# A two-layer graph network: first layer's experts scatter finished rows, and the second layer's sums start from them

### Which function is being tuned?

```python
...
xn = ln(x)
# h = keep the 32 largest of each row of xn @ W_neigh; neigh = segment_sum(h[src], dst) / max(deg, 1)
x = x + (xn @ W_self + neigh) + linear_attention_block_0(xn)
# each row goes to one of 32 experts, 256 -> 64 -> 256
x = x + relu(relu(ln(x) @ W1[e] + b1[e]) @ W2[e] + b2[e])
xn = ln(x)
# with a self loop per node, dinv = rsqrt(deg + 1):
# agg[n] = sum over edges into n, and n itself, of xn[src] * dinv[src] * dinv[n]
x = x + (agg @ W.T + b) + linear_attention_1(xn)
# each row goes to one of 8 experts, 256 -> 1024 -> 256, with a capacity, scaled by its gate probability
x = x + experts_1(ln(x))
```

### Which lines change?

The raw rows (x with their norm scale, offset and row number beside them, 260 values) are scattered to the slots. In a turn ScalarE norms the rows of a half for the transposes. After the experts, VectorE adds the result to x in the slot layout, takes the statistics, and makes the scaled table row beside the new row; dinv travels in the column that holds the gate probability in the second layer. GpSimd scatters both, 2 KB a row, by row number; an empty slot gets a number out of bounds and is dropped. The second layer gathers its table rows from that array with doubled indices, and reads back the rows x and the start of its sums. Rows have three input buffers and finished rows four. In the pair loop each half of the one-hots is made by four operations with a scalar per partition and no longer by one with broadcast operands.

```diff
-        table = [dr("table0", [NP, D]), dr("table1", [NP, D])]
-        slots = [dr("slots0", [NB0 * P, D]), dr("slots1", [XB1, XW])]
-        yslots = dr("yslots0", [NB0 * P, D])
+        table0 = dr("table0", [NP, D])
+        both = dr("both", [N, 2 * D])
+        table = [table0, both.rearrange("n (a f) -> (n a) f", a=2)]
+        slots = [dr("slots0", [NB0 * P, XW]), dr("slots1", [XB1, XW])]
...
+        x_home = [ring[:, W_SET:W_SET + X_SET], ring[:, W_SET + X_SET:W_SET + 2 * X_SET], TE[:, 0:X_SET]]
+
+        def xb0(q, h):
+            return x_home[q % 3][:, h * Q0 * XW:(h + 1) * Q0 * XW].rearrange("p (s f) -> p s f", s=Q0)
+
...
+        BOTH = Q0 * 2 * D
+        o1 = W_SET + 2 * X_SET
+        both0 = [b.rearrange("p (s f) -> p s f", s=Q0) for b in [ring[:, o1 + u * BOTH:o1 + (u + 1) * BOTH] for u in range(3)]
+                 + [acc[:, W_SET:W_SET + BOTH]]]
...
+                    for u in range(4):
+                        sp.wait_ge(e_sent[u], 16 * Q0 * ((2 * TURNS + 3 - u) // 4))
                     for c in range(NC):
-                        sp.wait_ge(S["rows_scaled"], c + 1)
-                        sp.dma_start(table[1][c * CN:(c + 1) * CN, :].rearrange("(j p) f -> p j f", p=P), a3[:, c * CT:(c + 1) * CT, 0:D]).then_inc(S["a_table_stored"], 16)
+                        n = CT - 1 if c == NC - 1 else CT
+                        sp.dma_start(X[:, c * CT:c * CT + n, 0:D], both[c * CN:c * CN + n * P, D:2 * D].rearrange("(j p) f -> p j f", p=P)).then_inc(x_in[c], 16)
+                    sp.dma_start(X[0:TAIL, NT - 1, 0:D], both[(NT - 1) * P:N, D:2 * D]).then_inc(x_in[NC - 1], 16)
+                    sp.wait_ge(S["sums_cleared"], 1)
+                    for c in range(NC):
+                        n = CT - 1 if c == NC - 1 else CT
+                        sp.dma_start(a3[:, c * CT:c * CT + n, 0:D], both[c * CN:c * CN + n * P, 0:D].rearrange("(j p) f -> p j f", p=P)).then_inc(S["sums_begun"], 16)
+                    sp.dma_start(a3[0:TAIL, NT - 1, 0:D], both[(NT - 1) * P:N, 0:D]).then_inc(S["sums_begun"], 16)
...
+                    def load_rows(q):
+                        for h in range(2):
+                            sp.dma_start(xb0(q, h), slots[0][q * (TURN0 * P) + h * (Q0 * P):q * (TURN0 * P) + (h + 1) * (Q0 * P), :].rearrange("(s p) f -> p s f", p=P)).then_inc(ex_in[q % 3][h], 16)
+
+                    def load_experts(q):
+                        for h in range(2):
+                            for s in range(Q0):
+                                b = q * TURN0 + h * Q0 + s
+                                e = sp.value_load(ebi[0:1, b:b + 1], min_val=0, max_val=E0 - 1)
+                                sp.dma_start(wb0(q % 2, h)[:, s, :], a["ew"][bass.ds(e, 1), :, :].rearrange("e p f -> p (e f)")).then_inc(e_in[q % 2][h], 16)
+
+                    sp.wait_ge(S["blocks_named"], 1)
                     sp.wait_ge(S["scattered"], 16 * NT)
-                    sp.wait_ge(S["blocks_named"], 1)
-
...
+                    load_rows(0)
+                    load_experts(0)
+                    load_rows(1)
+                    load_experts(1)
+                    for q in range(TURNS - 2):
+                        sp.wait_ge(S["e_rows"], 2 * q)
+                        load_rows(q + 2)
+                        sp.wait_ge(S["e_y_in_psum"], 2 * q + 3)
+                        load_experts(q + 2)
...
-                    gp.wait_ge(S["a_table_stored"], 16 * NC + 16)
+                    for u in range(4):
+                        gp.wait_ge(e_sent[u], 16 * Q0 * ((2 * TURNS + 3 - u) // 4))
+                    gp.wait_ge(S["src_doubled"], 1)
...
-                    for h in range(2):
-                        gp.wait_ge(e_put[h], 16 * (NB0 // TURN0) + 16)
-                    for t in range(NT):
-                        gp.indirect_dma_start(YB[:, t, :], None, yslots, bass.IndirectOffsetOnAxis(ap=gidx[:, t:t + 1], axis=0)).then_inc(back[t // CT], 16)
+                    gp.tensor_tensor(src[:], src[:], src[:], ALU.add).then_inc(S["src_doubled"], 1)
+                    for u in range(2 * TURNS):
+                        gp.wait_ge(S["e_rows"], u + 1)
+                        for k in range(Q0):
+                            gp.indirect_dma_start(both, bass.IndirectOffsetOnAxis(ap=eidx[:, u % 4, k:k + 1], axis=0), both0[u % 4][:, k, :], None,
+                                                  bounds_check=N - 1, oob_is_err=False).then_inc(e_sent[u % 4], 16)
...
+                    def row_root(c):
+                        ac.wait_ge(S["stat"], 2 * NC + c + 1)
+                        ac.activation(sd2[:, c % 2, :], mv2[:, c % 2, :, 1], ACT.Sqrt, bias=eps[:]).then_inc(S["stat_sd"], 1)
+
...
-                    if L == 0:
-                        ac.activation(acc[:, c * CT * D:(c + 1) * CT * D], XN[:].rearrange("p j f -> p (j f)"), ACT.Copy).then_inc(S["r_rows_copied"], 1)
...
+                    def slot_rows(q, h):
+                        ac.wait_ge(ex_in[q % 3][h], 16 * (q // 3 + 1))
+                        if q:
+                            ac.wait_ge(S["e_rows_transposed"], 2 * q + h - 1)
+                        b = xb0(q, h)
+                        for k in range(Q0):
+                            i = ac.activation(xn0[h][:, k, :], b[:, k, 0:D], ACT.Identity, scale=b[:, k, C_RS:C_RS + 1], bias=b[:, k, C_NM:C_NM + 1])
+                        i.then_inc(S["e_normed"], 1)
+
+                    def slot_root(u):
+                        ac.wait_ge(S["e_stat"], u + 1)
+                        ac.activation(sc0[:, u % 2, 0, :], mv0[:, u % 2, :, 1], ACT.Sqrt, bias=eps[:]).then_inc(S["e_sd"], 1)
+
+                    for h in range(2):
+                        slot_rows(0, h)
+                    for q in range(TURNS):
                         for h in range(2):
-                            held("e_rows_transposed", q * 2 + (h + 1))
+                            ac.wait_ge(S["e_rows_transposed"], q * 2 + (h + 1))
                             ac.activation(xbT0[h], ps[:, 2 * h * B:2 * h * B + Q0 * D], ACT.Copy).then_inc(S["e_xT_written"], 1)
                         for h in range(2):
...
+                            if q:
+                                slot_root(2 * q - 2 + h)
+                            ac.wait_ge(S["e_hidden_in_psum"], q * 2 + (h + 1))
+                            for k in range(Q0):
+                                i = ac.activation(h0[0:F0, h, k * P:(k + 1) * P], ps[0:F0, (4 + h) * B + k * P:(4 + h) * B + (k + 1) * P], ACT.Relu, bias=wb0(q % 2, h)[0:F0, k, EW - 1:EW])
                             i.then_inc(S["e_hidden_written"], 1)
-
...
+                        if q + 1 < TURNS:
+                            for h in range(2):
+                                slot_rows(q + 1, h)
+                    for h in range(2):
+                        slot_root(2 * TURNS - 2 + h)
...
+            def returned_rows():
+
+                def spread2(c):
+                    v.wait_ge(x_in[c], 64 if c == NC - 1 else 32)
+                    for j in range(CT):
+                        i = v.bn_stats(st2[:, c % 2, j, :], rows(c, j))
+                    do(i)
+                    for j in range(CT):
+                        i = v.bn_aggr(mv2[:, c % 2, j, :], st2[:, c % 2, j, :])
+                    i.then_inc(S["stat"], 1)
+
+                def scales2(c):
+                    v.wait_ge(S["stat_sd"], 2 * NC + c + 1)
+                    q = slice(c * CT, (c + 1) * CT)
+                    do(v.reciprocal(rs[:, q], sd2[:, c % 2, :]))
+                    v.scalar_tensor_tensor(nm[:, q], mv2[:, c % 2, :, 0], -1.0, rs[:, q], ALU.mult, ALU.mult).then_inc(S["stat_rs"], 1)
+
...
-                        v.tensor_tensor(oh[:, GH * h:GH * (h + 1), :], iota[:, bass.ds(w128, P)].unsqueeze(1).to_broadcast([P, GH, P]),
-                                        dst[:, bass.ds(g4 + GH * h, GH)].unsqueeze(2).to_broadcast([P, GH, P]), ALU.is_equal).then_inc(S["oh_half"], 1)
+                        for j in range(GH * h, GH * (h + 1)):
+                            i = v.tensor_scalar(oh[:, j, :], iota[:, bass.ds(w128, P)], dst[:, bass.ds(g4 + j, 1)], None, ALU.is_equal)
+                        i.then_inc(S["oh_half"], 1)
...
-                    def turn(q):
-                        for h in range(2):
-                            v.wait_ge(e_put[h], (q + 1) * 16)
-                            v.sem_inc(S["idle_v"], 1)
-                            held("e_y_in_psum", q * 2 + (h + 2))
-                            v.tensor_scalar(y0[h], ps[:, (6, 0)[h] * B:(6, 0)[h] * B + Q0 * D], 0.0, None, ALU.max).then_inc(S["e_y_written"], 1)
-
...
+                    v.memset(a3[:, NT - 1, 0:D], 0.0).then_inc(S["sums_cleared"], 1)
+
+                    def grown(u):
+                        q, h = u // 2, u % 2
+                        if u >= 4:
+                            v.wait_ge(e_sent[u % 4], 16 * Q0 * (u // 4))
+                        v.wait_ge(S["e_y_in_psum"], u + 2)
```

(144 more changed lines are left out.)

55 lines of the change are left out of this document (19 added, 36 removed).

### What did one profiled run look like?

One profiled execution on the slowest core, in us unless ns is written; L12 is line 12 of the kernel. 1 busy time (PEld: TensorE's weight loads), 2 busy tenths in 40 slices (PEclk: granted clock), 3 DMA queues, 4 the chain that ended last, 5 costly groups with the idle time before them and its releaser, 6 DMA issues.

```text
span 1811.6 us, 22518 instructions
## 1 busy us (share of the span) xinstructions
PE 1337.0 (74%) x5630; PEld 1049.3 (58%) x5631; DVE 753.6 (42%) x1729; ACT 377.5 (21%) x594; POOL 919.1 (51%) x922
## 2 busy tenths in 40 slices
PE   4777888888798756077237787877879783399996
PEld 3656666666676645066225565665668673176664
DVE  7975445454543356212322123555564243013314
ACT  3422232223100023023232211000000041124231
POOL 2137777777777710500457777777777401301011
PEclk8989899889998865578568888898889985699998
DMA  8523333333343300288444344333333202524320
GB/s 309 216 70 111 96 113 115 100 112 96 98 128 103 101 24 1 91 248 264 127 127 119 118 130 132 114 114 114 101 98 101 68 0 73 196 72 133 103 87 22
DMA packets 103887, 205.99 MB, mean 114 GB/s; under 512 B 18560, under 2 KB 66127, under 8 KB 102812
## 3 DMA queue, kind: packets, MB, share of 16 engines
q0 software_dynamic: 42768, 115.15, 21.9%
q1 hardware_dynamic: 61068, 90.26, 14.9%
HBM read 161.04 MB, written 45.86 MB: 114 GB/s over the span
## 4 chain that ended last, share of the span: by engine, by line
PE 46%; POOL 17%; DVE 13%; issue 11%; ACT 4%; DMA 3%; DVEq 2%; SPq 2%; POOLq 1%; ACTq 0%
PE ps L1425 14%; POOL ring L504 14%; PE ps L1609 6%; PE ps L1598 6%; PE ps L1407 3%; PE ps L1314 2%; POOL slots L529 2%; DVE Wk L1001 2%; PE ps L1541 2%; DVE m L998 2%; PE ps L1340 2%; PE ps L1308 1%; PE ps L1521 1%; POOL ring L536 1%; PE ps L1565 1%
## 5 line engine op out<-in xcount | busy, mean ns | idle before, releaser
L504 POOL DMA_INDIRECT ring<-table,src x784 | 789.4, 1007 | 253.1 <-issue 248.8
L1425 PE MATMUL ps<-ring,oh 128*128 x2336 | 584.2, 412 | 126.4 <-DVE oh L932 86.9
L1425 PEld LDWEIGHTS ps<-ring,oh 128*128 128x128 f32 x2336 | 475.9, 207 | 229.4 <-issue 149.6
L932 DVE TENSOR_TENSOR oh<-iota,dst 128x512 f32 x292 | 198.0, 692 | 435.2 <-PE ps L1425 339.1
L546 POOL DMA_INDIRECT out_dram<-Wk,oidx x32 | 31.5, 985 | 209.6 <-DVEq L1262 188.1
L1609 PE MATMUL ps<-ring,acc 128*128 128x256 f32 (+1 forms) x512 | 112.6, 381 | 0.8 <-ACT acc L801 0.8
L1598 PE MATMUL ps<-xT,ring 128*128 128x489 f32 x256 | 108.3, 582 | 1.1 <-issue 1.1
L1609 PEld LDWEIGHTS ps<-ring,acc 128*128 128x128 f32 (+1 forms) x512 | 94.2, 185 | 17.5 <-ACT acc L801 1.5
L1308 PE MATMUL ps<-ident,XN 128*128 128x128 f32 x200 | 35.9, 346 | 91.3 <-ACT XN L592 59.7
L1244 DVE TENSOR_TENSOR Wk<-ps,lng 128x768 f32<-128x768 f32 x7 | 6.7, 957 | 192.5 <-PE ps L1609 192.5
L536 POOL DMA_INDIRECT ring<-yslots,gidx x25 | 25.2, 1007 | 120.5 <-DMA yslots<-TE 113.2
(11 more groups left out here) (301 smaller groups left out, 1740.0 us busy)
## 6 DMA issues: line engine op xcount, KB each, us to landing
ring<-w_dram SPq DMA_DIRECT2D x16, 1024.0 KB, 7.1
ring<-table,src POOLq DMA_INDIRECT x784, 2.8
slots<-acc SPq DMA_DIRECT2D x4, 1792.0 KB, 8.1
xT<-xnT_d SPq DMA_DIRECT2D x10, 640.0 KB, 4.6
ring<-ew_dram SPq DMA_DIRECT2D x32, 192.5 KB, 3.0
acc<-ew_dram SPq DMA_DIRECT2D x24, 192.5 KB, 2.8
xnT_d<-xT SPq DMA_DIRECT2D x7, 640.0 KB, 3.7
slots<-acc SPq DMA_DIRECT2D x4, 1040.0 KB, 10.7
```

The lines of the kernel that those rows point to most:

```text
L504: gp.indirect_dma_start(ring4[:, g % R, j, 0:D], None, table[L], bass.IndirectOffsetOnAxis(ap=src[:, t:t + 1], axis=0)).then_inc(slot_in[g ...
L932: v.tensor_tensor(oh[:, GH * h:GH * (h + 1), :], iota[:, bass.ds(w128, P)].unsqueeze(1).to_broadcast([P, GH, P]), dst[:, bass.ds(g4 + GH * ...
L1425: i = mm(ps[:, bass.ds(((n + n0) % 2) * B + 6 * B, AP_)], oh[:, j, :], ring[:, bass.ds((g % R) * (GT * AP_) + j * AP_, AP_)], start=j == 0 ...
```

### How long did it take before?

| | |
|---|---|
| median time | 1810.85 us |
| profiled execution, its own time | 1813.39 us |
| its span in the profile | 1811.6 us |
| PE busy (share of the span) | 1337.0 us (74%) |
| DVE busy | 753.6 us (42%) |
| ACT busy | 377.5 us (21%) |
| POOL busy | 919.1 us (51%) |
| chain that ended last | PE 46%, POOL 17%, DVE 13%, issue 11% |

### What was expected?

GpSimd's gathers were taken to set both gather stages. Starting the second layer's first gather at 912 and not 924.6 us saves 12 us, less disturbed gathers 3 us: 1796 us predicted, range 1768 to 1820.

### Faster or slower?

The kernel needs nearly the same time, 0.19% more.

The changed kernel takes 1815.33 us (median of 14 runs, 1809.77 to 1818.64) against 1811.14 us for the kernel before on the same chip: a ratio of 1.0019, interval 1.0011 to 1.0028. It is slower by a fifth of a per cent, where 1796 us was forecast. The profiled execution took 1809.77 us, the fastest of the 14; a second profile of the changed kernel, from the last experiment, took 1817.93 us, and where the two differ both are given.

What follows compares the result with a forecast made beforehand.

Steps and rivals of the forecast that it cites:

- the second layer moves with its first gather: Second gather stage: GpSimd's gathers set the time, so the layer shifts with the start of its first gather, 924.58 us before.
- the first gather at 912: Start of second layer: last first-half result near 892, five steps to 905, scatters and landing to 912; 12 us saved.
- Never waited: Both gather stages: GpSimd issues a gather every 1.007 + 0.3 us, never waits for a free ring slot, and sets the time.
- the later start of the second layer's statistics: Second layer: its statistics start later, but this hides under the 497 us of gathers.
- hold up the next turn by 3.7 us: Experts, VectorE: result, statistics and send work lengthen the 14.1 us turn by some 3.7 us, 22 us over six.
- 5.4 was forecast: Experts: the second half's result step starts 5.4 us after the first half's and not 1.73.
- 3 us for gathers freed of disturbance: Both gather stages: gathers average 1.007 us against 0.94 undisturbed, 49 us over 784; the new one-hot form saves 3 us.
- its rival: Gather stages: four short operations disturb gathers more than one long one, adding 39 us, near 1838 us; chance of slower 0.18.
- TensorE slack in the pair loop: Pair loop: the one-hot form changes VectorE time only slightly, and TensorE has slack; no cost was counted.

Runs made afterwards that it cites:

- the last experiment: The unmodified changed kernel run and profiled again, on the same chip as the run with late gathers: 1.0016 (1.0007 to 1.0026) of the kernel before, 1816.4 us.

### Why was the prediction wrong?

**The main cause.** GpSimd gathers into a ring of 7 groups of 8 gathers; TensorE multiplies each group by one-hots from VectorE, once or more (each time is called a pair), and a group is free for new gathers when its last pair is done. The prediction said that the second layer moves with its first gather, because GpSimd never waited for a free group in the kernel before; 12 of the 15 us that it saw saved were the first gather at 912 and not 924.6 us. The change does start the gathers earlier, and by more than that: 32 us in its first profile and 27 us in a second one. It gains nothing from it: GpSimd then waits 35 to 38 us for free groups, where it waited 0 before. With the gathers of the changed kernel begun 25 us later, near where the kernel before begins them, the time is 1.0009 (0.9998 to 1.0020) of the kernel before, against 1.0016 (1.0007 to 1.0026) for the changed kernel itself on the same chip. That is the step that failed: the second layer is held by its pairs. Between 940 and 1410 us TensorE waits for no gather in the kernel before, and in the changed kernel it waits once, 4.3 us, in one profile and never in the other. The kernel ends up 4 us slower and not merely equal because its new form of the one-hots makes these pairs slower: it costs some 10 to 13 us in the second layer and gives 8.8 in the first. With the broadcast form put back in both layers the changed kernel took 0.9994 (0.9982 to 1.0007) of the kernel before.

**What sets the second layer.** Two legs, in series. The first runs from the first pair to the moment when the 34th of 49 groups has been used and the 41st may be fetched: pairs interleaved with the attention on TensorE and VectorE. It takes 395 to 397 us with broadcast one-hots and 405 to 408 us with scalar ones, in all eight profiles, whether the gathers start at 892 or at 924 us. The second leg runs from that gather to the last add: 107 to 108 us in seven of the eight and 104.7 in the other. Two chains run side by side in it, 72 gathers and the last 28 pairs, and they are almost equally long. With broadcast one-hots (3.53 us a pair) the pairs catch up with the gathers and wait for them twice, 7.5 us in all in the kernel before and 7.1 in each of the two changed forms with broadcast ones; the last add follows the last gather's start by 13.7 us. With scalar ones no pair waits for a gather in this leg: in the changed kernel the 28 pairs run back to back, 3.82 us each, and the last add follows the last gather's start by 16.6 us. In the kernel before GpSimd met the first leg's end 5 us late; so the gathers had only 5 us to give before the pair loop took over. "Never waited" was read as "sets the time alone", and a lead of 5 us less than a full ring was not looked for.

**The first pair hardly moved.** In the kernel before it waited for the first group to land, which hung on the first gather; in the changed kernel it waits for the starting sums. From the first layer's last add to the second layer's first pair the kernel before takes 275.9 us and the changed kernel 277.1 and 278.9. The path that fell away (store, gather back, statistics, table) was replaced by one of nearly the same length. Up to the last result the experts take 11.1 to 12.7 us more, counted from the first layer's last add; after it, the first pair comes 9.6 to 9.9 us sooner (55.3 to 55.6 us and not 65.2). Those 55 us hold the last scatters and then the return of 6.4 MB of rows and sums, which with the gathers fill the DMA engines to a share of 0.97 for 32 us; VectorE waits 13.5 us for the sums. With the load of the sums left out (the kernel then lacks the self loops), it takes 1804.3 us, 0.8% below the changed one, though its gathers start no earlier. So in the changed kernel the start of the first pair counts, and the start of the first gather does not. The prediction let the later start of the second layer's statistics hide under 497 us of gathers (507 us from the first to the last in the kernel before); it does not hide.

**The turns of the experts: right in kind, too large in size.** It was said that the result and statistics of one half, and the sending of the half before, hold up the next turn by 3.7 us, 22 us over six turns. The second-half result step does start 5.1 us after the first half's (868.37 to 873.49; 5.4 was forecast, 1.73 before). But six turns, from the first turn's first-half result to the last turn's, take 95.8 and 96.6 us against 82.3: 13.5 to 14.3 us more, some 2.3 a turn. The last result of the turns comes only 2 us later than before in the one profile and 7.6 in the other, because the first result stands 15 us earlier in the changed kernel (772.57 against 787.48) in the one and 10 in the other, 9 and 5 of them from the first layer. What gives the rest was not tested; the rows now have their own loads ahead of the weights. This error was in the kernel's favour: the gathers could start at 892 and 898 us, where 912 was forecast, and still the time did not fall.

**The one-hots: two effects, and the prediction had a part of one.** It counted 3 us for gathers freed of disturbance; its rival, that four short operations disturb the gathers more than one long one, did not come true. With the second layer's one-hots left broadcast in the changed kernel, scalar ones in the first layer alone take it from 1814.6 to 1805.8 us. In the first layer GpSimd never waits for a free group, TensorE waits 20.0 us for gathers in the kernel before and 7.0 and 12.6 in the changed one, and slow gathers (over 1.02 us; an undisturbed one takes 0.95) fall from 77 to 36 there (81 to 34 in that pair of runs). The Trainium skill, "SBUF — State Buffer", section "Who interferes with whom", says that a VectorE instruction with two SBUF inputs contends with a GpSimd instruction that reads SBUF. The count agrees in all eight profiles: 60 to 81 slow gathers in a layer with the broadcast form, 13 to 37 with the scalar form. No run shows which port is held, or whether it is the second input or the length of the operation that counts.

In the second layer the same form costs. A half takes VectorE 0.87 us and not 0.69, a pair 3.84 us and not 3.53, and the first leg 10 us more. The prediction gave TensorE slack in the pair loop; in the second layer there is none in the first leg, where pairs share TensorE and VectorE with the attention, and only some 7 us in the second leg. The Trainium skill, "VectorE: DVE Perf Modes", section "The TRN2 errata — SBUF-src ops pay a fixed extra latency per instruction", has SBUF-source operations pay a fixed cost per instruction, so that many small tiles pay it each time; four operations of 128 elements in 0.87 us against one of 512 in 0.69 agree with it.

**The account.** In the second profile of the changed kernel (1817.93 us against 1813.39): the first layer −5.1 us, the middle +3.0, the second layer's first leg +5.8 to the 41st group's gather (11 us slower, less the 5 by which the kernel before fetched that group late), the rest +0.4; together +4.1 at the last add, and 4.5 in the time. The restructuring alone measures 0.9994 (0.9982 to 1.0007); with scalar one-hots where gathers bind, and broadcast ones where pairs bind, 0.9947. What the restructuring loses in the turns and by waiting for the sums it gets back from the path that fell away; the scalar form gives about 8.8 us in the first layer and takes about 10 in the second by the profiles, 13 by the times.

**What stays open.** The scalar form alone, in the kernel before, gave 8.0 us, though by the first leg it should lose 5 of the first layer's gain again. In its profile the first layer gives 5.1 us, the second layer from first pair to last add takes back only 1.8 (its pairs run at 3.73 us in the second leg, not 3.82), and the stage between is 5.0 us shorter, most of it in the experts, which the edit does not touch; one profile cannot say whether that is chance. No run undoes the work of the turns by itself, so its price is read from traces alone. The first profile of the changed kernel is 8 us shorter than the second, 4 of them in the first layer; what makes executions differ so was not studied.

### What carries over to other kernels?

An engine that never waits for a buffer is not thereby the one that sets the time: look for how early its buffer was free, and take that as all that an earlier start can give. In a producer and consumer loop with a ring, mark in the trace the moment when the last refills become possible; the end is that moment plus the longer of two chains, the refills or the consumer's remaining work, and an earlier first fetch moves neither. Look also at what the consumer waits for: in the kernel before it waited for gathers for only 7.5 us after the second layer's first pair. Where one instruction form quickens the producer and slows the consumer, choose it stage by stage, by which of the two binds there.

### What did the runs show of the hardware?

Gathers of 128 rows on GpSimd's queue were issued every 1.25 us (0.95 us and a gap of 0.30) when nothing disturbed them, in both layers and from rows of 1 KB that lie 2 KB apart as well as from dense ones. Four one-hot operations of 128 elements on VectorE took 0.87 us in a row against 0.69 for one of 512, and yet disturbed the gathers less: 24 gathers over 1.02 us in 392, against 64, in the second layer.
